# Chunk loads moved from SyncE's queue to GpSimd's queue, between its reciprocal roots, in a float32 conditioned transformer block

### What does this kernel compute?

```python
# x (2, 2048, 512), cond (2, 512); D = 512, H = 16 heads of 32, FF = 1024, all float32
ada = silu(c) @ Wada + bada
shift_msa, scale_msa, gate_msa, shift_mlp, scale_mlp, gate_mlp = split(ada, 6, axis=-1)
h = _ln(x) * (1.0 + scale_msa) + shift_msa
q, k, v = h @ Wq + bq, h @ Wk + bk, h @ Wv + bv          # each split into 16 heads
A = softmax((q @ k.T) / sqrt(32), axis=-1)               # per batch and head
out = A @ v                                              # heads put side by side again
x = x + gate_msa * (out @ Wo + bo)
h2 = _ln(x) * (1.0 + scale_mlp) + shift_mlp
m = gelu(h2 @ W1 + b1, exact) @ W2 + b2
return x + gate_mlp * m
```

### What was edited?

SyncE's stream keeps the loads of the start (x of chunks 0 and 1, Wada pieces 0 and 1, the three weights, bv) and then only stores through chunk 5. The loads of x for chunks 2 to 7, of Wada pieces 2 to 5, of the biases and of w2 are issued by GpSimd to its own queue, in between its roots; they keep their waits, except that SyncE's stream no longer orders them against stores. The x loads on GpSimd's queue signal semaphores of their own. In the loop after chunk 1, SyncE's stream loses `next_x`, `load_w(3)` and `load_w(4)` with their waits, and keeps the store of the gate rows and `load_late(0)`.

```diff
         @block.sync
-            next_x(0, 0, *ORDER[2])
-            store_qk(0, *ORDER[0])
-            load_ada_first()
-            store_v(0, *ORDER[0])
-            load_biases()
-            next_x(1, 1, *ORDER[3])
-            store_qk(1, *ORDER[1])
-            sp.wait_ge(ada_mm, 3)
-            load_ada(4)
-            store_v(1, *ORDER[1])
-            sp.wait_ge(ada_mm, 4)
-            load_ada(5)
+
+            for n in range(LOOP):
+                store_qk(n, *ORDER[n])
+                store_v(n, *ORDER[n])
...
             for n in range(LOOP, NCHUNK - 2):
-                next_x(n, n % 2, *ORDER[n + 2])
...
         @block.gpsimd
-            for n in range(NCHUNK - 2):
-                root(n, mv_ok, eps_ok, rstd_ok)
+            def load_ada_first():
+                pool.wait_ge(ada_mm, 2)
+                for n in range(2):
+                    pool.wait_ge(w_hi, n + 1)
+                    pool.wait_ge(w_lo, n + 1)
+                    load_ada(pool, 2 + n)
+
+            def load_biases():
+                for w, r in enumerate((bo, b2)):
+                    for b in range(B):
+                        pool.dma_start(gate_b[:, w, b, :], on_all_partitions(r)).then_inc(bias_in, 16)
+                pool.wait_ge(w_hi, 3)
+                pool.wait_ge(w_lo, 3)
+                for w, r in enumerate((bada[2 * D:3 * D], bada[5 * D:6 * D])):
+                    for b in range(B):
+                        pool.dma_start(gate[:, w, b, :], on_all_partitions(r)).then_inc(bias_in, 16)
+
+            def next_x(n, p, b, c):
+
+                pool.wait_ge(xT_mm, (n + 1) * KC)
+                load_x_mixed(pool, p, b, c, x_next)
+
+            root(0, mv_ok, eps_ok, rstd_ok)
+            root(1, mv_ok, eps_ok, rstd_ok)
+            next_x(0, 0, *ORDER[2])
+            load_ada_first()
+            root(2, mv_ok, eps_ok, rstd_ok)
+            load_biases()
+            next_x(1, 1, *ORDER[3])
+            root(3, mv_ok, eps_ok, rstd_ok)
+            next_x(2, 0, *ORDER[4])
+            for n in range(2):
+                pool.wait_ge(ada_mm, 3 + n)
+                load_ada(pool, 4 + n)
+            root(4, mv_ok, eps_ok, rstd_ok)
+            next_x(3, 1, *ORDER[5])
+            for n in range(2):
+                pool.wait_ge(ada_mm, 5 + n)
+                load_w(pool, 3 + n)
+            root(5, mv_ok, eps_ok, rstd_ok)
+            next_x(4, 0, *ORDER[6])
             load_first()
             load_q(pool, q_lo[0], qk_lo, 0, lo0_in)
-            for n in range(NCHUNK - 2, NCHUNK):
-                root(n, mv_ok, eps_ok, rstd_ok)
+            root(6, mv_ok, eps_ok, rstd_ok)
+            next_x(5, 1, *ORDER[7])
+            root(7, mv_ok, eps_ok, rstd_ok)
...
         @block.vector
-                dve.wait_ge(x_in[p], turn * 16 + 16)
+                dve.wait_ge(x_next[p] if turn else x_in[p], turn * 16 if turn else 16)
```

More of the change, by code:

```diff
@@ L282, in block_kernel @@
         x_in = [sem(f"x_in{b}") for b in range(2)]
+        x_next = [sem(f"x_next{b}") for b in range(2)]
         stats_ok = sem("stats_ok")
@@ L427, in load_hi, with load_x_mixed, load_ada, load_w @@
             load_k(queue, k_hi[u], qk_hi, g, done)
+        def load_x_mixed(queue, p, b, c, done):
+            rows = x[bass.ds(b, 1)].rearrange("o (p r) d -> p (o r) d", r=MIX)
+            queue.dma_start(x1c[p], rows[:, bass.ds(c * TT, TT), :]).then_inc(done[p], 16)
+        def load_ada(queue, n):
+            queue.dma_start(ada_at[n], rows_of(wada, n * D)).then_inc(ada_in[n], 16)
+        def load_w(queue, n):
+            queue.dma_start(w_pieces[n][1], w_pieces[n][0]).then_inc(w_in[n], 16)
@@ L429, in _, with on_all_partitions @@
+        def on_all_partitions(r):
+            return r.rearrange("(o d) -> o d", o=1).broadcast_to((P, D))
         @block.sync
         def _(sp):
[L431 to L449, removed]
+            load_x_mixed(sp, 0, *ORDER[0], x_in)
+            load_ada(sp, 0)
+            load_ada(sp, 1)
+            load_w(sp, 0)
             for s in start_at_one:
                 sp.sem_inc(s, START)
-            load_w(1)
-            load_w(2)
-            load_x_mixed(1, *ORDER[1])
+            load_w(sp, 1)
@@ L455, in _ @@
+            load_w(sp, 2)
+            load_x_mixed(sp, 1, *ORDER[1], x_in)
             sp.dma_start(bv_rows[:], on_all_partitions(bv)).then_inc(bv_in, 16)
[L456 to L471, removed]
@@ L485, in store_v @@
                     sp.dma_start(v_dram[bass.ds(c * CH + t * P, P), b * D:(b + 1) * D], v_st[:, t % 2, :]).then_inc(v_out[t % 2], 16)
-            def next_x(n, p, b, c):
-                sp.wait_ge(xT_mm, (n + 1) * KC)
-                load_x_mixed(p, b, c)
             def stored(chunks):
@@ L575, in _ @@
                 store_qk(n, *ORDER[n])
-                if n == LOOP:
-                    sp.wait_ge(ada_mm, 5)
-                    load_w(3)
                 store_v(n, *ORDER[n])
-                if n == LOOP:
-                    sp.wait_ge(ada_mm, 6)
-                    load_w(4)
             n = NCHUNK - 2
```

### What does the profiler show before the change?

The page is one execution under the profiler, slowest core; times in us unless marked ns, Lnnn a source line. Parts: engine busy times, 40 slices in busy tenths (PEclk is TensorE's granted clock), DMA queues, the critical chain, the costliest instruction groups (busy, mean ns, idle before and its releaser), DMA issues.

```text
span 2404.3 us, 48501 instructions
## 1 busy us (share of the span) xinstructions
PE 2354.7 (98%) x19312; PEld 1337.6 (56%) x19312; DVE 1746.1 (73%) x2866; ACT 1403.3 (58%) x2593; POOL 1675.5 (70%) x806
## 2 busy tenths in 40 slices
PE   7799999999999999999999999999999989999999
PEld 5578774444444444444444444444444458888887
DVE  5345747888888888888888888888888756665653
ACT  3232227777777777777777777777777742222221
POOL 0001038999999999999999999999999932223320
PEclk9899999999999999999999999999999989999999
DMA  6676463232323233232323223232323223222200
GB/s 220 200 223 206 127 189 81 65 83 62 85 66 87 61 72 75 64 75 58 80 56 83 56 65 74 68 71 60 78 56 78 70 74 91 71 70 70 71 36 35
DMA packets 211340, 211.14 MB, mean 88 GB/s; under 512 B 118557, under 2 KB 151325, under 8 KB 201961
## 3 DMA queue, kind: packets, MB, share of 16 engines
q1 hardware_dynamic: 204898, 200.91, 32.3%
q0 software_dynamic: 3936, 5.53, 1.0%
q10 hardware_dynamic: 2280, 1.63, 0.3%
HBM read 147.11 MB, written 60.59 MB: 86 GB/s over the span
## 4 chain that ended last, share of the span: by engine, by line
PE 90%; DMA 3%; ACT 3%; DVE 2%; issue 1%; SPq 0%; ACTq 0%; POOL 0%; DVEq 0%
PE ps L1449 21%; PE ps L1306 18%; PE ps L1425 11%; PE ps L1413 11%; PE ps L1555 7%; PE ps L1438 7%; PE ps L1427 6%; PE ps L1429 5%; PE ps L1434 3%; DMA q_lo<-work 1%; ACT work L903 1%; PE ps L1315 1%; DMA v_rows<-work 1%; PE ps L1346 1%; DMA k_lo<-work 1%
## 5 line engine op out<-in xcount | busy, mean ns | idle before, releaser
L1141 DVE TENSOR_REDUCE part_max<-ps 128x1 f32<-128x512 f32 x1968 | 1222.1, 682 | 263.9 <-PE ps L1413 263.8
L925 ACT ACTIVATE work<-ps 128x512 f32<-128x512 f32 x2048 | 1057.7, 604 | 330.8 <-PE ps L1434 289.8
L766 POOL TENSOR_TENSOR work<-work 128x1024 f32<-128x1024 f32 x314 | 741.9, 2416 | 25.9 <-ACT work L925 25.6
L766 POOL TENSOR_TENSOR gate<-gate,work 128x1024 f32<-128x1024 f32 x288 | 674.9, 2402 | 14.7 <-ACT work L925 14.7
L1449 PE MATMUL ps<-work 128*32 128x512 f32 x4096 | 546.4, 605 | 0.1
L1413 PE MATMUL ps<-acts_r 32*128 32x512 f32 x1328 | 413.0, 471 | 2.1 <-ACT work L925 0.5
L1306 PE MATMUL ps<-acts_r,weights_r 128*128 128x512 f32 x1536 | 383.8, 399 | 15.8 <-DVE acts_r L1051 15.1
L1306 PEld LDWEIGHTS ps<-acts_r,weights_r 128*128 128x128 f32 x1536 | 292.3, 192 | 81.4 <-issue 10.0
L1425 PEld LDWEIGHTS ps<-acts_r 32*128 32x128 f32 x1408 | 142.4, 182 | 306.6 <-DVE part_max L1141 175.2
L1425 PE MATMUL ps<-acts_r 32*128 32x512 f32 x1408 | 292.4, 466 | 3.0 <-DVE work L1064 1.6
L1427 PE MATMUL ps<-acts_r 32*128 32x512 f32 x1408 | 253.5, 394 | 0.0
(11 more groups left out here) (106 smaller groups left out, 2821.0 us busy)
## 6 DMA issues: line engine op xcount, KB each, us to landing
acts_r<-k_lo SPq DMA_DIRECT2D x124, 256.0 KB, 4.7
acts_r<-k_hi SPq DMA_DIRECT2D x120, 256.0 KB, 4.6
work<-in_x SPq DMA_DIRECT2D x16, 1024.0 KB, 5.7
q_hi<-work SPq DMA_DIRECT2D x32, 256.0 KB, 2.9
q_lo<-work SPq DMA_DIRECT2D x32, 256.0 KB, 3.4
k_hi<-work SPq DMA_DIRECT2D x32, 256.0 KB, 2.6
k_lo<-work SPq DMA_DIRECT2D x32, 256.0 KB, 3.3
v_rows<-work SPq DMA_DIRECT2D x32, 256.0 KB, 2.3
```

Source lines behind the costliest of these rows:

```text
L766: nc.gpsimd.tensor_tensor(acc[:, at], first, prob[:, t % RING, at], ALU.add).then_inc(add_ok, 1)
L925: nc.scalar.activation(prob[:, t % RING, j * CH:(j + 1) * CH], ps[:, bank, :], ACT.Exp, scale=SCALE).then_inc(exp_ok, 1)
L1141: nc.vector.tensor_reduce(part_max[:, r * TT + q // NQ, q % NQ:q % NQ + 1], ps[:, bank, :], AX.X, ALU.max).then_inc(a_max, 1)
```

### What were the times without the change?

| | us |
|---|---|
| median of 3 runs | 2407.62 (2405.33 to 2412.79) |
| profiled execution: its time / its span | 2406.26 / 2404.3 |
| TensorE (PE) busy, of the span | 2354.7 (98%) |
| chain that ended last, share on PE / DMA / ACT / DVE | 90% / 3% / 3% / 2% |

### What was predicted before the run?

TensorE, busy for 98% of the span, was taken as the bound, so only its first-stage losses could be won: 10.3 and 6.1 us, at most 16.4, less 3 us, giving 2394 us, range 2388 to 2406 us.

### Faster or slower?

New time over old: 0.9961, so close to no change.

| | before | after |
|---|---|---|
| median of 15 runs each, us | 2405.68 (2403.37 to 2412.79) | 2395.65 (2391.68 to 2403.40) |
| ratio, 95% interval | | 0.9961 [0.9951, 0.9970] |
| profiled execution: time / span, us | 2406.26 / 2404.3 | 2395.17 / 2393.4 |
| TensorE busy, us | 2354.7 | 2350.0 |

In these runs the changed kernel is 10 us faster. In a later set, beside the kernel before again, it measured 2397.89 against 2403.05 us, 5 us faster, with a ratio of 0.9976 [0.9966, 0.9987]. So the gain is 5 to 10 us, and these runs do not place it more closely.

What follows compares the result with a forecast made beforehand.

Steps and rivals of the forecast that it cites:

- What TensorE loses in the first stage is all that can be won, and it stays won: Whole kernel: TensorE is busy 98% of the span; only two first-stage holes can be won, at most 16.4 us, kept through attention.
- The first hole: Wada pieces issued at 56.57 us ahead of v stores: TensorE stands 8.54 us, then 12 slow matmuls; 10.3 us together.
- The second hole: VectorE waits 8.81 us for x of chunk 3 behind bias loads; TensorE's idle and slow matmuls make 6.1 us.
- I take off 3 us: Estimated cost of 3 MB of loads meeting 4 MB of stores in some 22 us, landing q and k stores later.
- The rival: Loads on their own queue halve the stores' bandwidth; 2 to 3 us hole per chunk, near 2415 us; slower by over 0.3%: 0.07.

### Why was the prediction nearly right in its sum and wrong in its terms?

**The main cause of the 5 to 10 us.** Before the change, TensorE lost 17.7 us between 36 us and the end of chunk 1, 12.6 us idle and 5.1 us of slow clock after it; after the change it loses 9.1 us there, 6.2 us of it in a new hole near 44 us. The matmuls on Wada piece 3 start at 106.86 instead of 115.49 us and attention at 350.94 instead of 360.08 us. Up to the start of the first product of chunk 0 (25.58 and 25.52 us) the traces agree within 0.1 us, and from the first MLP block to the end both kernels take the same 416.3 to 416.4 us. What held TensorE was the order in SyncE's one queue, two 1 MB loads ahead of the v stores of chunk 0, and eight bias loads and x of chunk 3 ahead of the first q stores of chunk 1. The v store landed in time afterwards, and the first q store of chunk 1 near 85.3 instead of 91.0 us. With the v stores alone put ahead of the two Wada pieces, in one queue, the kernel was 5.8 us faster than before; with x of chunk 3 put ahead of the pair as well, in one queue, the matmuls on Wada piece 3 started 6.9 us earlier, against 8.6 us with the second queue. Of each of these, 0.5 to 0.7 us was already there ahead of the holes, at 44 us, and is not shown to come from the change: behind the same idle gap the first 72 matmuls of chunk 0 took 19.01 us before, 18.09 us with the one queue and 18.41 us in the changed kernel.

**What TensorE loses in the first stage is all that can be won, and it stays won.** Right to within 2 us for the change, but not as a rule: with x of chunk 3 alone put ahead of the biases, the 4.0 us won by the end of chunk 1 were gone by the first MLP block. In the changed kernel the 8.6 us of chunks 0 and 1 became 9.1 us at the start of attention and 10.9 us at the end of the traces. The extra 1.8 us fell where attention hands over to the MLP: 48 matmuls took 12.79 us before and 11.18 us after, with a granted clock of 0.79 from 1976 to 1984 us before and 1.00 after. The same 48 matmuls took 12.8 us in four of the eight traces of this case and 11.2 us in the other four, with kernels that have all loads in one queue among both, so I do not credit the change with it.

**The first hole is worth 10.3 us.** The mechanism was right, the term too large. The wait for the v store fell from 8.0 to 0.7 us, but 2.3 us of TensorE's hole stayed, in every run in which that store came in time (3.4 us in one): the next product needs the last transpose, ScalarE's two passes and VectorE's remainder. The bracket on TensorE names one releaser and holds all that stood in series before it. Worth of this hole: 8.54 + 1.73 - 2.26 = 8.0 us. (The 1.73 is 4.75 - 3.02 us; the prediction had 1.80, since it set the length in one view, 4.75, against the shorter 2.95 that another view gives for the same kind of group.)

**The second hole is worth 6.1 us, since x of chunk 3 comes in time or nearly, and ScalarE falls behind with it.** The result was nearly right, the reason wrong: this is the step that failed in its mechanism. ScalarE did not wait for x. It waited for the store of the first q product of chunk 1, which stood behind the biases and x in the queue. Before the change that store landed near 91.0 us and ScalarE went on at 91.37; after it, near 85.3 and at 85.73. The profile names TensorE for ScalarE's 11.3 us of idle before the change, though that product had long been done. x itself landed at 85.0 instead of 89.6 us, VectorE still waited 6.4 us for it, and TensorE idled only 0.64 us. The biases were issued at 65.4 us, not near 60, as the root ahead of them came late behind the new hole. Moving x alone ahead of the biases in the one queue ended VectorE's wait, yet TensorE's hole only shrank from 3.4 to 2.1 us and the time did not change measurably (ratio 0.9995), with ScalarE held for 9.3 us by that q store. The prediction also left out the 12 matmuls right behind the hole, which took 4.87 us before and 3.33 after. In all, 3.38 + 0.71 - 0.64 us of idle and 1.80 + 1.54 = 3.3 us of slow clock went (3.78 - 1.98 and 4.87 - 3.33): 6.8 us. That this is near 6.1 us was luck in part.

**I take off 3 us for loads that meet the q and k stores.** The step that failed in size: these loads cost 6.2 us, 3.81 us idle and 2.39 us of slow clock near 44 us. The prediction compared 318 GB/s with the 322 GB/s of the fullest stretch, which gave the bytes their room but asked nothing of latency. A q product can be stored only when the store two products earlier has landed, and ScalarE waited 12.9 us for one instead of 7.2 us. TensorE writes its products into four banks in turn; by an estimate from the length of a product, 2.8 to 3.0 us, the three further banks cover 8 to 9 us of that, not 12.9. With the pair alone on GpSimd's queue the same hole came (2.28 us idle, 1.62 us slow); with x of chunk 2 on that queue and the pair held back it did not. The rival had feared a new hole of 2 to 3 us in every chunk: it came once, in chunk 0, and from the matmuls on Wada piece 3 to attention the changed kernel took 244.1 us, before 244.6 us. The three terms, 8.0 + 6.8 - 6.2, give 8.6 us, where the prediction had 16.4 - 3 = 13.4 us. That error of 4.8 us was mostly cancelled by chance: the kernel before measured 1.9 us less over 15 runs than the 2407.62 us that the prediction started from, and the handover to the MLP gave 1.8 us. In the later set of runs the whole gain was 5 us, against the 13.4 us of this sum.

**Was the second queue needed?** This was not asked in the prediction, and it is the more useful question. On the same chip the kernel with one queue, in the order v stores, x of chunk 3, Wada pair, biases, measured 0.9981 [0.9973, 0.9990] of before, the changed kernel 0.9976 [0.9966, 0.9987]: no difference that these runs can tell. The Trainium skill, in "DMA: Bandwidth & Descriptors", section "Issuing engines are not separate DMA queues", says that transfers issued by different engines run on the same DMA engines and interleave, so that issuing from several saves only issue time. The times agree with it. The traces add a reservation, on which transfer waits: with one queue, behind 5 MB of loads, the first q stores of chunk 1 held ScalarE for 15.9 us, with two queues for 7.9 us in the first trace, and on the chip that ran both TensorE reached Wada piece 3 1.6 us earlier with two. The second queue changed who waits, and the total by little.

**Could the loss of 6.2 us be avoided by issuing the pair later?** Not in the way tried. With the pair behind the third root, then x of chunk 3, then the biases, the hole near 44 us was gone, but idle of 3.4 us near 65 us and 3.3 us near 94 us came in its place, and the ratio to before was 0.9973 [0.9963, 0.9984]. Not tried was x of chunk 2 ahead of GpSimd's second root: the kernel before loads it from 23 to 28 us, when nothing else needs the DMA engines until 36 us, and the change moved it to 35.09 us. Every arrangement that was tried left 9 to 14 us of loss in these two chunks.

**What stays open.** Between the matmuls on Wada piece 3 and the start of attention the traces take 242.1 to 246.8 us, and from there to the end of the first MLP block 1625.4 to 1630.8 us. With the pair alone on GpSimd's queue the 4.3 us won by the end of chunk 1 had shrunk to 2 us at the start of attention. Why was not followed up. It also bounds what a single trace can say. The kernel before alone spread from 2398.4 to 2408.8 us over 54 runs beside the experiments, and its time goes with the mean granted clock of the run: 2407.5 us on average at 0.991 (11 runs), 2402.5 at 0.994 (18 runs), 2398.7 at 0.996 (4 runs). Where in the kernel that clock is lost was not looked into, and why the gain was 10 us in one set and 5 us in the other, with intervals that just overlap, stays open too.

### What carries over to other kernels?

Where loads and small stores share a queue and the stores recycle a two-deep buffer, look first at what stands ahead of each store: a reordering of issues in the one stream gave what a second queue gave, as far as the runs on one chip can tell. When loads move to an earlier stretch, compare the landing time of one store there with the slack of the buffers, not the mean GB/s with the peak. And subtract from an idle bracket the chain that would still run without the named releaser: of 8.54 us put down to a late store, 2.3 us stayed. And where a bracket names an engine that had long been done, look for a store or load landing just before: the 11.3 us put down to TensorE ended with a q store.

### What did the runs show of the hardware that was not expected?

**The eight bias loads keep the DMA engines busy at less than half the rate.** Each reads one row of 2 KB into all 128 partitions. Stages of the kernel after; the biases are issued from 65 to 70 us, x of chunk 3 at 69.84 us behind them:

```profile
70.00:74.00 4.00, 3.12 (x15) 2.55 (x16) 0.69 (x1) 0.14 (x2) 0.38 (x1) 1.00 0.91 165
74.00:78.00 4.00, 4.00 (x21) 3.33 (x20) 1.55 (x3) 2.67 (x4) 0.00 (x0) 1.00 0.98 184
78.00:82.00 4.00, 4.00 (x22) 3.29 (x21) 0.64 (x1) 0.00 (x0) 0.00 (x0) 1.00 1.04 392
```

At 0.98 of the engines' time 184 GB/s are moved, and at 1.04, once x and the q stores have the engines, 392. That it is the one source row was not tried alone. If so, these 2 MB take the engines' time of more than 4 MB, by an estimate from 184 and 392 GB/s, and they are the first load to thin out.

**The same hole can be followed by either clock.** After 2.26 us of idle at the end of chunk 0 the changed kernel's 12 matmuls took 3.04 us in one execution and 4.58 us in the other, with the granted clock from 68 to 74 us at 1.00 and at 0.72 (full is 2.4 GHz, the lower level half of it). The end of chunk 1 took no notice (the matmuls on Wada piece 3 start at 106.86 and 106.97 us): in the second execution the 24 matmuls behind the hole near 44 us had taken 7.38 instead of 8.13 us, and the idle gap of 0.64 us in chunk 1 was gone.
